# Attention with relative positions: the first pass ahead of the key tiles, and value products between the two halves of a tile's scores

**Profiler page.** The page is one execution under the profiler, slowest core; times in us unless marked ns, Lnnn a source line. Parts: engine busy times, 40 slices in busy tenths (PEclk is TensorE's granted clock), DMA queues, the critical chain, the costliest instruction groups (busy, mean ns, idle before and its releaser), DMA issues. The chain is left out here.

```text
span 1820.8 us, 31236 instructions
## 1 busy us (share of the span) xinstructions
PE 1441.0 (79%) x10665; PEld 757.8 (42%) x10665; DVE 1293.9 (71%) x3592; ACT 1029.0 (57%) x1940; POOL 535.8 (29%) x625
## 2 busy tenths in 40 slices
PE   5465898998998998898898898873566665589996
PEld 3232343343343343343343343222345454467885
DVE  6475777777777777777777777606788998558784
ACT  1111654654654654654654654560487887639996
POOL 2405144244244244244244244132222222101111
PEclk9555988988988988988988988986677877899998
DMA  7798857757758757757757756000789999425443
GB/s 140 219 213 217 214 136 180 192 132 180 194 132 180 194 134 178 194 132 180 193 133 179 194 133 155 3 23 21 319 342 357 367 370 354 185 96 195 180 171 147
DMA packets 182662, 339.48 MB, mean 186 GB/s; under 512 B 20594, under 2 KB 159218, under 8 KB 174338
## 3 DMA queue, kind: packets, MB, share of 16 engines
q1 hardware_dynamic: 171778, 198.62, 43.8%
q0 software_dynamic: 9216, 138.94, 19.6%
q10 hardware_dynamic: 1536, 0.20, 0.1%
HBM read 257.04 MB, written 80.27 MB: 185 GB/s over the span
## 5 line engine op out<-in xcount | busy, mean ns | idle before, releaser
L861 ACT ACTIVATE at_prob<-at_scores 128x1024 f32<-128x1024 f32 x512 | 517.8, 1025 | 450.7 <-PE at_scores L787 449.4
L919 DVE TENSOR_REDUCE at_mx<-at_ring 128x1 f32<-128x416 f32 (+1 forms) x989 | 524.3, 586 | 209.5 <-PE at_ring L757 207.7
L646 POOL TENSOR_SCALAR at_win<-at_win,at_mrow 128x384 f32<-128x384 f32 x256 | 312.8, 1250 | 230.2 <-DVE at_mrow L923 230.2
L816 PE MATMUL at_ctx<-at_prob,at_vh 128*32 128x512 f32 x2048 | 292.9, 647 | 2.2 <-ACT at_prob L861 0.3
L1305 ACT ACTIVATE le_q_prod<-le_q_rows,le_q_hid 128x128 f32<-128x128 f32 x768 | 228.4, 387 | 90.4 <-DVE le_q_hid L1278 89.2
L1274 DVE CUSTOM_DVE_ANT_0 le_q_prod<-le_q_rows,le_q_token 128x128 f32<-128x128 f32 x768 | 214.4, 346 | 17.6 <-DMA le_q_rows<-in_v_leaves,le_q_index 7.3
L1369 PE MATMUL le_q_ps<-ident,le_q_prod 128*128 128x128 f32 x768 | 132.9, 346 | 115.5 <-ACT le_q_prod L1305 115.1
L653 POOL COPY at_ext<-at_ext 128x512 f32<-128x512 f32 x128 | 76.9, 616 | 492.6 <-ACT at_ext L847 492.6
L757 PE MATMUL at_ring<-at_ra,at_qa 57*128 57x416 bf16 (+7 forms) x586 | 178.3, 364 | 40.9 <-DVE at_mx L919 23.8
L757 PE MATMUL at_ring<-at_la,at_qa 57*128 57x416 bf16 (+9 forms) x587 | 153.9, 325 | 34.5 <-DVE at_mx L919 22.6
L1369 PEld LDWEIGHTS le_q_ps<-ident,le_q_prod 128*128 128x128 f32 x768 | 117.9, 181 | 132.9 <-ACT le_q_prod L1305 132.9
(11 more groups left out here) (234 smaller groups left out, 1837.6 us busy)
## 6 DMA issues: line engine op xcount, KB each, us to landing
skew_scratch<-at_ext SPq DMA_DIRECT2D x128, 512.0 KB, 7.2
at_c_win<-skew_scratch SPq DMA_DIRECT2D x64, 512.0 KB, 8.8
at_p_win<-skew_scratch SPq DMA_DIRECT2D x128, 256.0 KB, 8.7
at_la<-k_left_stack SPq DMA_DIRECT2D x32, 240.0 KB
at_lb<-k_left_stack SPq DMA_DIRECT2D x32, 240.0 KB
at_qa<-q_stack SPq DMA_DIRECT2D x32, 228.0 KB
at_qb<-q_stack SPq DMA_DIRECT2D x32, 228.0 KB
at_ra<-k_left_stack SPq DMA_DIRECT2D x32, 192.0 KB
```

Source lines behind the costliest of these rows:

```text
L646: nc.gpsimd.tensor_scalar(near, near, mrow[:, pb, i:i + 1], None, ALU.subtract).then_inc(win_less, 1)
L816: last = nc.tensor.matmul(ctx_ps[32 * g:32 * (g + 1), :], vh[:, pb, j, :], prob[:, (2 * j + half) % 4, b * BANK:(b + 1) * BANK], start=(j ...
L861: nc.scalar.activation(prob[:, n % 4, :], scores[:, n % 2, :, :].rearrange("p b q -> p (b q)"), ACT.Exp, scale=SCALE).then_inc(exped, 1)
L919: nc.vector.reduce_max(mx[:, i, 6 + u:7 + u], bank(ha, pos)[:, 0:far_units(i)[u][0]], AX.X).then_inc(far_max, 1)
```

**Timings so far.**

- time, median of 3 runs: 1822.46 us (1818.84 to 1827.01)
- profiled execution: time, span: 1822.57 us, 1820.8 us
- granted TensorE clock, mean of the span: 0.839
- busy: TensorE, VectorE, ScalarE, GpSimd: 1441.0, 1293.9, 1029.0, 535.8 us
- row maxima (L923), 16 times, start of the first and of the last: 147.5 and 1176.2 us
- exponentials (L861), x512: 517.8 us busy, 1025 ns each, 450.7 us idle before them
- value products (L816), x2048: 292.9 us busy, 2.2 us idle before them
- far-unit maxima (L919), x989: 524.3 us busy, 586 ns each, 209.5 us idle before them

**Reference program.**

```python
h = layernorm(x) * (1 + ca) + sa
# attention, b=1, t=2048, 16 heads, d_k=8
rel_pos = clip(k - q + 64, 0, 127)        # relative positions saturate beyond 64 keys
scores = einsum(Q, K) * scale
scores = scores + take(Q @ pos_key, rel_pos) + swap(take(K @ pos_query, p2c_pos))
probs = softmax(scores, axis=-1)
ctx = einsum(probs, V)
x = x + ga * (ctx @ Wo.T + bo)
# then a routed feed-forward part with three trees, an attention of width 128 and a fourth tree
```

**Modification.** The units of a head's first pass are put in an order that begins with ten plain units (`EARLY = 10`). These ten are no longer done in the head's own steps but in the last two steps of the period before, five beside key tile 14 and five beside key tile 15 (`TAIL = 2`). The other units end with step 14, so the row maxima are turned at the start of step 15. ScalarE sends its half of the rows ahead of the first exponential of key tile 15. The first step, which has no key tile, has a share of 0.8 of the units instead of 1.8. The value products of tile j - 1 are issued behind the first half of tile j's scores instead of the second. The body of the loop over the maxima on VectorE moves into a function.

```diff
--- before.py
+++ after.py
@@ -80,7 +80,9 @@
 N_A = N_UNITS + 1 + 2
 RING = 3
 assert N_A % RING == 0
-FIRST_SHARE, LAST_SHARE = 1.8, 0.3
+FIRST_SHARE = 0.8
+EARLY = 10
+TAIL = 2
 N_B = 2 * NT
 GI = NT // 2
 
@@ -461,17 +463,20 @@
         NEAR = [[first, first + 1], [first + 2, first + 3], [BLANK, strip, strip + 1],
                 [first + 4, first + 5], [first + 6, first + 7], [BLANK, strip + 2, strip + 3]]
         TABLES = [[u, u + 1] for u in range(0, N_TAB, 2)]
-        LATER = ordered(list(zip(NEAR + TABLES, (4, 4, 4, 4, 4, 4, 7, 7, 7, 19))))
+        LATER = ordered([([], EARLY)] + list(zip(NEAR + TABLES, (3, 3, 3, 3, 3, 3, 5, 5, 5, 21))))
         FIRST = ordered([([], 28)] + list(zip(NEAR + TABLES, (3, 3, 3, 3, 3, 3, 4, 4, 4, 6))))
 
-        share = [FIRST_SHARE] + [1.0] * (NT - 1) + [LAST_SHARE]
-
-        def steps_of(order):
-            weight = [0 if n == BLANK else 2 if N_TAB <= n < N_TAB + N_WIN else 1 for n in order]
-            ends = [sum(share[:s + 1]) * sum(weight[:-1]) / sum(share) for s in range(STEPS)]
-            return [next(s for s in range(STEPS) if sum(weight[:pos]) < ends[s] + 1e-6) for pos in range(N_A - 1)] + [NT]
-
-        STEP_LATER, STEP_FIRST = steps_of(LATER), steps_of(FIRST)
+        def steps_of(order, early):
+
+            last = NT - TAIL
+            share = [FIRST_SHARE] + [1.0] * last
+            weight = [0 if n == BLANK or pos < early else 2 if N_TAB <= n < N_TAB + N_WIN else 1
+                      for pos, n in enumerate(order)]
+            ends = [sum(share[:s + 1]) * sum(weight[:-1]) / sum(share) for s in range(last + 1)]
+            return [next(s for s in range(last + 1) if sum(weight[:pos]) < ends[s] + 1e-6) for pos in range(N_A - 1)
+                    ] + [last + 1]
+
+        STEP_LATER, STEP_FIRST = steps_of(LATER, EARLY), steps_of(FIRST, 0)
 
         def is_first(ha):
             return isinstance(ha, int) and ha == 0
@@ -499,8 +504,11 @@
 
             for s in range(STEPS):
                 step_of = STEP_FIRST if is_first(ha) else STEP_LATER
-                us = [("a", pos) for pos in range(N_A) if step_of[pos] == s and not empty(ha, order_of(ha)[pos])
-                      ] if ha is not None else []
+                us = [("a", pos) for pos in range(0 if is_first(ha) else EARLY, N_A)
+                      if step_of[pos] == s and not empty(ha, order_of(ha)[pos])] if ha is not None else []
+                tail = s - (STEPS - TAIL)
+                if ha is not None and not is_last(ha) and tail >= 0:
+                    us += [("next", pos) for pos in range(EARLY * tail // TAIL, EARLY * (tail + 1) // TAIL)]
                 ks = [("b", 2 * (s - 1)), ("b", 2 * (s - 1) + 1)] if hb is not None and s > 0 else []
                 n = max(len(us), 1)
                 for x in range(n):
@@ -822,9 +830,11 @@
                 for kind, n in merged(ha, hb):
                     if kind == "a":
                         unit_a(ha, pa, n)
+                    elif kind == "next":
+                        unit_a(ha + 1, 1 - pa, n)
                     else:
                         scores_b(hb, pb, n)
-                        if n % 2 and n > 1:
+                        if n % 2 == 0 and n > 1:
                             values_b(hb, pb, n // 2 - 1)
                 if hb is not None:
                     values_b(hb, pb, NT - 1)
@@ -837,6 +847,11 @@
 
         @block.scalar
         def _(act):
+            def rows_out(ha, pa):
+
+                act.wait_ge(m_split, 3 * (ha + 1))
+                send_rows(nc.scalar, pa, 0)
+
             def keep_table(h, u, out):
 
                 act.wait_ge(tabbed, h * N_TAB + u + 1)
@@ -851,9 +866,13 @@
 
             def run(ha, pa, hb, pb):
                 for kind, n in merged(ha, hb):
+                    if kind == "next":
+                        continue
                     if kind == "a":
                         pos, n = n, order_of(ha)[n]
                     if kind == "b":
+                        if n == N_B - 2 and ha is not None:
+                            rows_out(ha, pa)
                         act.wait_ge(score, hb * N_B + n + 1)
                         if not (isinstance(hb, int) and hb == 0 and n < 4):
 
@@ -874,10 +893,8 @@
                         nc.scalar.copy(win[:, pa, first:end, SPAN * (q + 1):SPAN * (q + 2)],
                                        bank(ha, pos)[:, 0:SPAN * (end - first)].rearrange("p (i k) -> p i k", k=SPAN)
                                        ).then_inc(strip_kept, 1)
-                if ha is not None:
-
-                    act.wait_ge(m_split, 3 * (ha + 1))
-                    send_rows(nc.scalar, pa, 0)
+                if ha is not None and hb is None:
+                    rows_out(ha, pa)
 
             iterations(act, run)
 
@@ VectorE @@
+            def maxima(ha, pa, first_pos, end_pos):
+                for pos in range(first_pos, end_pos):
...
+                        nc.vector.reduce_max(mx[:, i, 6 + u:7 + u], bank(ha, pos)[:, 0:far_units(i)[u][0]], AX.X
+                                             ).then_inc(far_max, 1)
+
             def run(ha, pa, hb, pb):
                 if ha is not None:
-                    if not (isinstance(ha, int) and ha == 0):
-                        dve.wait_ge(maxed, ha)
-                    for pos, n in enumerate(order_of(ha)[:-1]):
...
+                    maxima(ha, pa, 0 if is_first(ha) else EARLY, N_A - 1)
                     dve.wait_ge(far_max, (ha + 1) * N_FAR)
                     nc.vector.reduce_max(mrow[:, pa, :], mx[:], AX.X).then_inc(maxed, 1)
...
                     nc.vector.tensor_copy(mpart[:, pa, 2, :], left).then_inc(m_split, 1)
+                    if not is_last(ha):
+                        dve.wait_ge(maxed, ha + 1)
+                        maxima(ha + 1, 1 - pa, 0, EARLY)
```

More of the change, by code:

```diff
@@ L888, in _ @@
             dve.wait_ge(cleared, 1)
+            def maxima(ha, pa, first_pos, end_pos):
+                for pos in range(first_pos, end_pos):
+                    n = order_of(ha)[pos]
+                    if n < N_TAB:
+                        continue
+                    if n >= N_NEAR or n < N_TAB + N_WIN:
+                        dve.wait_ge(unit, ha * N_COUNTED + counted_to(ha, pos))
+                    if n < N_NEAR:
+                        q, first, end = window_tiles(n - N_TAB)
+                        kept = win[:, pa, first:end, SPAN * (q + 1):SPAN * (q + 2)]
+                        if n < N_TAB + N_WIN:
+                            for group in range(first // TG, (end + TG - 1) // TG):
+                                dve.wait_ge(c_in[group], (ha + 1) * 16)
+                            if n == N_TAB and isinstance(ha, int) and ha == 0:
+                                dve.wait_ge(made, 1)
+                            if n == N_TAB and not (isinstance(ha, int) and ha < 2):
+                                dve.wait_ge(pv, (ha - 1) * NT)
+                            banked = bank(ha, pos)[:, 0:SPAN * (end - first)].rearrange("p (i k) -> p i k", k=SPAN)
+                            nc.vector.tensor_tensor(kept, banked, c_win[:, first:end, SPAN * q:SPAN * (q + 1)], ALU.add
+                                                    ).then_inc(near_kept, 1)
+                            dve.wait_ge(near_kept, ha * N_WIN + n - N_TAB + 1)
+                        else:
+                            dve.wait_ge(strip_kept, ha * N_STRIP + n - N_TAB - N_WIN + 1)
+                        nc.vector.reduce_max(mx[:, first:end, q + 1], kept, AX.X).then_inc(win_max, 1)
+                    else:
+                        i, u = divmod(n - N_NEAR, FU)
+                        nc.vector.reduce_max(mx[:, i, 6 + u:7 + u], bank(ha, pos)[:, 0:far_units(i)[u][0]], AX.X
+                                             ).then_inc(far_max, 1)
```

**Predicted.** The attention loop, 15 periods of 68.6 us carried by TensorE, was taken as the bound. Boundary 3, clock 1.5 and value products about 1 us gave 5.5 x 15 = 82 us, 70 kept: 1752 us, range 1695 to 1816.

**Effect.** Slower: a run takes 0.85% more time than it did.

| | before | after |
|---|---|---|
| median | 1825.14 us (6 runs) | 1839.51 us (6 runs) |
| ratio | | 1.0085, 95% interval 1.0071 to 1.0100 |
| span of the profiled execution | 1820.8 us | 1836.6 us |
| granted TensorE clock | 0.839 | 0.854 |
| far-unit maxima, idle before them | 209.5 us | 168.6 us |

A forecast was written before the change was run, and what follows sets the result against it.

The forecast's parts named there:

- The boundary: End of a head, where ScalarE idles 9.71 us: 4.5 us off this stretch, about 1.5 back in fuller tiles, 3 us net.
- The clock: TensorE's 0.50 stretch after the sparse passage costs about 3 us a head; half a chance of avoiding it: 1.5 us.
- Adding the terms: Over the attention loop: 5.5 us a head times 15 gives 82 us, 70 kept because ScalarE table copies can delay exponentials.
- The value products between the halves: In plain tiles, VectorE gets time to free banks; exponential waits replace this in half: 0.03 to 0.1 us a tile.
- The forecast's way of being slower: Tiles' value products wait 0.3 us more than bank waits gave back, 5 us a head; near 1850 us; slower 0.10.

**Why the prediction was wrong: the key tiles took back what the opening gave, and the loop's ends weren't counted.**

Forecast were 1752 us, in a range of 1695 to 1816, as a sum of 5.5 us a head over 15 heads. Measured were 1839.5 us, 14.4 above the kernel before.

**The main cause.** In the merged loop the change wins nothing: the opening of a head is 4.5 us shorter and the key tiles are 4.5 us longer. Outside the loop it costs time. Of the 15.8 us between the two profiled spans, 7.5 are in the last pass (40.0 to 47.5 us), 6.0 before the result of head 0, and 0.0 in the 13 steady periods, which take 885.0 us in both kernels. The other 2.3 are in the last merged period and in the code behind the attention. With the value products put back in heads 0 and 15 alone the last pass fell to 38.0 us and the kernel took 1825.4 us, 0.11% above the one before, within its interval of -0.04% to +0.26%.

**The last pass and head 0 (a step left out).** The sum counted 15 merged heads and put the ends of the loop at nothing. In the last pass there are no first-pass units to cover anything. Behind the first half of the next tile the value products need an exponential that has just begun, and the second half's scores stand behind them on TensorE. So the exponential (1.02 us), the value products (1.07) and the scores form one chain, and a key tile behind the first two goes from about 2.1 us to between 2.4 and 3.0. TensorE's weight loads for the value products wait there for ScalarE 15 times, 15.5 us in all. In head 0 the opening isn't shortened (maxima at 147.1 and first exponential at 171.8 us, against 147.5 and 171.5), since the rows arrive by DMA only then: TensorE stands still for 9.55 us for them, against 2.00 before, as units that filled this wait are now done in the key tiles, which take 60.2 us instead of 54.6. Two other kernels, one with the code before and one with the changed code up to there, had the result of head 0 at 226.2 and 232.1 us, again 6.0 apart. With only the first-pass part it came at 235.0 us, so the loss is there without the value products moved; moved alone they cost 7.8 us there, with 17 us more at the lower clock in its tiles than before. At 1.5 us for each 3.4 us, the price measured below, this is nearly all of it by estimate. So the two losses don't add.

**The boundary, 4.5 us off and 1.5 back (the step that failed most).** The 4.5 were right: from the last exponential of a head to the first of the next it takes 6.27 us instead of 10.73. The 1.5 given back by fuller tiles were too few. In the changed kernel the tiles take 4.5 us more, so 3 us a head became nothing. Key tiles 3 to 14, which run at the full clock in both kernels, take 45.3 us against 41.7. Tile 14 alone has 2.2 of these 3.6 (3.43 to 5.64 us), with the weight loads of the third early unit standing still for 1.78 us for the bank in which the turned maxima lie until they are split. Three early units ahead of the split need all three banks, and this wasn't seen. With the first-pass part alone these twelve tiles took 44.3 us in every second head, at the full clock, so 2.6 of the 3.6 are this part's and 1.0 the value products'.

**The clock, 1.5 us.** The forecast put the lower level at 3 us a head and gave half a chance that a shorter sparse passage avoids the fall. It didn't: the stretch at 0.50 shrank from 17.1 to 13.7 us a head and no more. The 3 us were too few: in the changed kernel with useless matmuls a stretch of 3.4 us cost 1.5 and one of 13.7 us cost 5.4. By this price, which is an estimate for other kernels, the shorter stretch should have given the changed kernel about 1.5 us a head; its period is the same, so at equal clock its loop takes about that much more than before. That there is time to be won here was right: with 2.4 us of useless matmuls a head in the passage the clock stayed at 1.00 in most heads, the period there fell from 68.27 to 65.08 us, and the changed kernel took 1811.9 us, 0.6% faster than the kernel before. The Trainium skill, in TensorE: Matmul & The Clock Gate, section "HAM oscillation — how this bites in real kernels", tells of a loop in which a wait ahead of every tile brings the clock down each time, and the next tile begins at the lower level. The trace agrees in the fall after every head and in the dense tiles that then run at the lower level, but TensorE isn't idle here: in a window of 4 us of the passage it was busy for 2.89 us, with matmuls of 64 columns and waits between them.

**Adding the terms.** The sum took what changes in a head as independent of the rest and multiplied it by 15. As long as the clock falls once a head, small changes aren't. Kernels with different work in the loop keep the same mean period over long stretches:

| kernel | period | mean, us | all 13 periods, us |
|---|---|---|---|
| before | constant | 68.27 | 885.0 |
| changed | constant | 68.27 | 885.0 |
| value products alone moved | nearly constant behind the first | 68.27 | 889.6 |
| before, 1.1 us of matmuls more in each head | repeats every four | 68.27 | 886.9 |
| before, useless matmuls in the passage, clock still falls | repeats every three | 68.26 | 887.9 |
| changed, first-pass part alone, for eight periods | repeats every two | 68.27 | 876.3 |
| changed, useless matmuls, clock falls seldom | constant but for one (65.46) while it doesn't | 65.08 | 860.8 |

1.1 us of work more in each of 16 heads cost 2.6 us in all, not 15 to 18. So added work is absorbed while the clock falls once a head, and the last row shows that the period drops where the fall is gone. How the fall holds the period is argued: the level seems to change at instants that the heads don't set (four in a row came about 68.3 us apart in the kernel before with useless matmuls, where the heads took 66.5 to 69.6), and the longer the lower level lasts past the sparse work, the more of the dense tiles it meets. That a saving is absorbed in the same way isn't shown. The changed kernel has none to absorb by the tiles above, and the first-pass part alone left the pattern after eight periods and won 8.7 us over the 13, with the clock still falling. What the loop of the kernel before would take with no fall of the clock wasn't measured.

**The value products between the halves, 1 us a head.** In late tiles the mechanism was right: moved alone they took key tiles 8 to 14 from 24.8 to 23.1 us. In tiles 3 to 7 they lost more (16.9 to 19.7 us, with 3.4 us of the lower clock falling into these tiles, though over the whole head it lasts 3.4 us less). The period stayed at 68.27 us, so the 1 us didn't come. The forecast's way of being slower, waits for the exponential that outweigh the bank waits, has the right mechanism for the last pass, though it was priced for the merged tiles.

**What to carry to other kernels.**

Work moved out of a sparse passage has to be priced where it lands, tile by tile and at the same granted clock; here the tiles took back all of it. Ahead of multiplying a change by the number of iterations, look at whether the granted clock falls and rises once an iteration. If it does, small changes may not add up, and what keeps the clock from falling, even useless matmuls in the sparse passage, can be worth more. Cost the first and the last iteration of a software pipeline apart, since an order that is covered in the middle can be a bare chain there (here 0.3 to 0.9 us in each key tile of the last pass but the first). And work moved across an end in a ring of buffers must be held against what still occupies the ring.

**What the hardware showed that was not expected.**

- Six kernels with different work had the same mean period over eight or more heads, 68.26 to 68.27 us, some of them in patterns of two, three or four periods (65.84 and 70.69 us in turn in one of them).
- Useless work made a kernel faster: 2.4 us of matmuls a head more, 27.6 us less in all.
- In the changed kernel TensorE had matmuls for 2.89 us in the 4 us ahead of a fall of the clock (640 to 644 us), small ones with waits between them. In the same passage filled with useless matmuls it had them for 4.00 of 4 us, and the clock stayed up.
- In one kernel a period with 3.4 us at the lower level took 1.5 us more than one with none, and 13.7 us cost 5.4.
